# Adding the bias row to x on GpSimd during the projection phase instead of during the filter

## The diff under test

The bias of chunk k is added as soon as its transposes are done (x of that chunk is no longer read by the normalisation), ahead of the feed-forward of chunk k-1 in the order of POOL's program. The first phase gets all 16 additions of `biasrow`, and the filter phase keeps only the last feed-forward addition. DVE's last stage waits for the feed-forward additions instead of the bias additions.

```diff
             def add_biases(k):
 
-                at = x[:, ds(k * 2, 2), :]
-                nc.gpsimd.tensor_tensor(at, at, biasrow[:, :].unsqueeze(1).to_broadcast([P, 2, D]),
-                                        ALU.add).then_inc(biases_added, 1)
+                pool.wait_ge(xT_mm[KH - 1], k + 1)
+                for u in range(2):
+                    at = x[:, chunk_tiles(k, 2 * u, 2), :]
+                    nc.gpsimd.tensor_tensor(at, at, biasrow[:, :].unsqueeze(1).to_broadcast([P, 2, D]),
+                                            ALU.add).then_inc(biases_added, 1)
 
             clear_T(range(8, G // GS))
             pool.wait_ge(biasrow_done, 1)
-            with pool.Fori(0, CHUNKS - 1) as k:
-                add_ffn(k)
-            with pool.Fori(0, 2 * (CHUNKS - 1)) as k:
-                pool.wait_ge(ffn_added[1], CHUNKS - 1)
+            add_biases(0)
+            for k in range(1, CHUNKS):
                 add_biases(k)
-
+                pool.wait_ge(biases_added, 2 * k)
+                add_ffn(k - 1)
+            pool.wait_ge(biases_added, 2 * CHUNKS)
             add_ffn(CHUNKS - 1)
-            for u in range(2):
-                pool.wait_ge(ffn_added[u], CHUNKS)
-                add_biases(2 * (CHUNKS - 1) + u)
...
             y_low(1, 1)
-            dve.wait_ge(biases_added, 2 * CHUNKS)
+            for u in range(2):
+                dve.wait_ge(ffn_added[u], CHUNKS)
```

## What the kernel has to compute

```python
# x: (2, 2048, 256) f32; D_IN = D_PROJ = D_OUT = 256; MEM = 40
def _L0_attn_ref(xn, W1, bias1, W2, bias2, memory_weights):
    p = jnp.matmul(xn, W1) + bias1
    p = _fsmn_memory(p, memory_weights)      # causal filter over 40 time steps, per feature
    return jnp.matmul(p, W2) + bias2         # plus memory_weights[0] times the sum of the rest

def _L0_ffn_ref(xn, weight, alpha, bias):
    w_eff = ternary_quantize(weight) * alpha
    return jnp.einsum('bsd,od->bso', xn, w_eff) + bias

xn = _layernorm(x)
x = x + _L0_attn_ref(xn, ...) + _L0_ffn_ref(xn, ...)
```

## The kernel as it stood

| | us |
|---|---|
| median of 3 runs | 133.44 (133.36 to 133.66) |
| profiled execution, its own time | 134.48 |
| span of its profile | 132.7 |
| DVE busy | 117.6 (89%) |
| PE busy | 113.7 (86%) |
| POOL busy | 82.4 (62%) |
| ACT busy | 67.7 (51%) |
| share of DVE in the chain that ended last | 66% |
| DVE busy from 43.3 to 49.4 us (6.1 us) | 5.96 |
| PE busy from 73.6 to 90.0 us (16.4 us) | 16.40 |

### Profiler output for the unedited kernel

The page is one execution under the profiler, slowest core; times in us unless marked ns, Lnnn a source line. Parts: engine busy times, 40 slices in busy tenths (PEclk is TensorE's granted clock), DMA queues, the critical chain, the costliest instruction groups (busy, mean ns, idle before and its releaser), DMA issues.

```text
span 132.7 us, 2444 instructions
## 1 busy us (share of the span) xinstructions
PE 113.7 (86%) x786; PEld 102.1 (77%) x786; DVE 117.6 (89%) x226; ACT 67.7 (51%) x149; POOL 82.4 (62%) x76
## 2 busy tenths in 40 slices
PE   6815998965999999999999999999609859899991
PEld 6805876754887786959999999999509849699990
DVE  0779959899999999978749999999999999999991
ACT  4171614716978888788233332253064176677500
POOL 8783799980254352608399999999925005677700
PEclk9996589999999999999999999999995999999999
DMA  3998104996999000000000000000000003444577
GB/s 117 253 320 178 38 0 98 332 294 105 158 189 196 11 0 0 0 0 5 0 0 0 5 0 0 0 5 0 2 0 0 0 0 105 138 160 162 201 253 254
DMA packets 26941, 11.87 MB, mean 89 GB/s; under 512 B 17546, under 2 KB 26932, under 8 KB 26932
## 3 DMA queue, kind: packets, MB, share of 16 engines
q1 hardware_dynamic: 26932, 11.76, 34.4%
HBM read 7.46 MB, written 4.29 MB: 89 GB/s over the span
## 4 chain that ended last, share of the span: by engine, by line
DVE 66%; PE 22%; DMA 4%; issue 3%; ACT 2%; SPq 1%; ACTq 0%; DVEq 0%
DVE late L600 15%; DVE p L609 9%; DVE p L510 9%; DVE stats L463 6%; DVE lo L504 5%; DVE xn L519 4%; DMA W<-in_L_attn_W_dram 4%; DVE newt L483 3%; DVE late L597 2%; PE pT_ps L723 2%; PE o_ps L847 2%; PE pT_ps L724 2%; DVE p L186 2%; PE o_ps L852 2%; DVE x L671 2%
## 5 line engine op out<-in xcount | busy, mean ns | idle before, releaser
L274 POOL TENSOR_TENSOR x<-x,ffn 128x512 f32 (+1 forms) x16 | 20.8, 1317 | 22.8 <-ACT ffn L347 22.7
L811 PE MATMUL y_ps<-p,T 128*128 128x128 f32 x256 | 30.9, 283 | 4.2 <-ACT T L420 4.2
L811 PEld LDWEIGHTS y_ps<-p,T 128*128 128x128 f32 x256 | 30.2, 199 | 4.5 <-ACT T L420 4.4
L280 POOL TENSOR_TENSOR x<-x,biasrow 128x512 f32 (+1 forms) x16 | 25.5, 1629 | 0.2 <-POOL x L274 0.2
L510 DVE STREAM_TRANSPOSE p<-pT_ps 128x512 f32<-128x512 f32 x16 | 17.0, 1134 | 3.4 <-PE pT_ps L731 3.4
L600 DVE SCALAR_TENSOR_TENSOR late<-ends,taps,late 128x756 f32<-128x756 f32 (+5 forms) x12 | 19.8, 1724 | 0.0
L420 ACT ACTIVATE T<-y_ps 128x512 f32 (+1 forms) x16 | 9.5, 595 | 17.3 <-PE y_ps L811 17.3
L609 DVE STREAM_TRANSPOSE p<-T 128x512 f32<-128x512 f32 x16 | 16.8, 1072 | 0.0
L742 PE MATMUL o_ps<-wT,hi 128*128 128x256 f32 x64 | 16.1, 290 | 0.2 <-ACT wT L388 0.2
L723 PE MATMUL pT_ps<-hi,W1h 128*128 128x512 f32 x32 | 14.4, 449 | 2.2 <-ACT hi L340 2.2
L743 PE MATMUL o_ps<-wT,lo 128*128 128x256 f32 x64 | 15.4, 279 | 0.0
(11 more groups left out here) (87 smaller groups left out, 230.3 us busy)
## 6 DMA issues: line engine op xcount, KB each, us to landing
out_dram<-x SPq DMA_DIRECT2D x15, 256.0 KB, 2.2
x<-n_L_attn_input_data_dram SPq DMA_DIRECT2D x7, 512.0 KB, 6.7
T<-padded_taps SPq DMA_DIRECT2D x8, 256.0 KB, 5.1
x<-n_L_attn_input_data_dram SPq DMA_DIRECT2D x2, 256.0 KB, 2.9
W<-in_L_attn_W_dram SPq DMA_DIRECT2D x2, 256.0 KB, 4.4
ffn<-in_L_ffn_weight_dram SPq DMA_DIRECT2D x1, 256.0 KB, 5.6
out_dram<-x SPq DMA_DIRECT2D x2, 128.0 KB, 2.1
biases<-in_L_attn_bias_dram SPq DMA_DIRECT2D x1, 128.0 KB, 5.7
```

What stands on the lines that cost most here:

```text
L274: nc.gpsimd.tensor_tensor(at, at, ffn[u][:, :].rearrange("p (t c) -> p t c", t=2), ALU.add).then_inc(ffn_added[u], 1)
L280: nc.gpsimd.tensor_tensor(at, at, biasrow[:, :].unsqueeze(1).to_broadcast([P, 2, D]), ALU.add).then_inc(biases_added, 1)
L811: last = mm(y_ps[s % 2][:, g * B * NB:(g + 1) * B * NB], T[:, i * (SLOTS * GS) + s * GS + g, lag, :, :].rearrange("p q j -> p (q j)"), mov ...
```

## On the chip

The kernel now needs 2.8% more time.

| | before | after |
|---|---|---|
| median, us | 133.55 (133.36 to 133.97, 4 runs) | 137.11 (136.73 to 138.26, 4 runs) |
| ratio to before, 95% interval | | 1.0276 (1.0210 to 1.0343) |
| span of the profile, us | 132.7 | 135.3 |
| DVE busy, us | 117.6 | 114.3 |
| POOL busy, us | 82.4 | 76.3 |

A forecast was written before the change was run, and what follows sets the result against it. DVE was taken to bound the first phase and, held up by POOL, the filter phase. Its terms summed as 133.4 + 14.3 - 7.5 = 140.2 us; it predicted 140.0 us, range 136.0 to 143.0.

The forecast's parts named there:

- two mechanisms: Filter phase: DVE freed of bias additions, 7.5 us gained; first phase: Newton operations wait for POOL's bias additions, 14.3 us lost.
- the size of the cost in the first phase: First phase: it ends 14.3 us later, from 10.4 us over four chunks and about 3.9 us at the start.
- DVE bounds the first phase: First phase: a 6.15 us chunk keeps DVE nearly always busy; its small Newton operations come last and release ACT's normalisation.
- Two Newton operations more per chunk wait for an addition: First phase: newton_b and newton_c each wait for a 1.28 us bias addition, 2.6 us per chunk, 10.4 us for four.
- At the start POOL is never idle: Start of POOL's additions: four more bias additions ahead of its work, so the Newton chain at 31.9 pays about 3.9 us.
- The filter phase gives back 7.5 us: Filter phase: late needs some 6 us instead of 19.8; half 1 is turned at about 97.5 instead of 105.0.
- The third phase is unchanged: After the turn of half 1: the prediction's sum has no term for this stretch.
- The strongest other side: First phase: Newton operations pass back to back between two POOL additions, its pace stays, 126 us; chance of faster 0.12.

## Afterwards

### Why the prediction was right on the direction, and where it was too high

It forecast slower, 140.0 us in a range of 136.0 to 143.0; 137.11 us was measured. Its two mechanisms are the ones that the runs show. The step that missed is the size of the cost in the first phase: 14.3 us in its sum, 11.0 measured.

**The main cause.** The Newton chain is the four small operations in a row by which DVE refines 1/std of a chunk (`newton_a`, `newton_b`, `newton_c`, `shifts`). After the change the two bias additions of a chunk fall into the middle of it, and `newton_b` and `newton_c` each wait until one of them is over: on 128x4 elements they took 1.22 and 1.19 us after the change, against 0.16 us for `newton_b` before, where it found POOL idle. A chunk takes 8.18 us instead of 6.15, and with the start the filter begins 10.99 us later (counted from POOL's first addition), of which 7.46 us come back, since the filter phase is rid of the additions. With the same additions moved to where DVE takes statistics (and in POOL's order behind the feed-forward of the chunk before), the kernel took 126.00 us, against 137.11 with the change and 133.55 to 133.95 before.

- *DVE bounds the first phase, so that what lengthens its small operations lengthens the phase.* Right. What came on top in the chunk (2.03 us) stood on DVE in `newton_b` and `newton_c`, and the chunk's length followed it.
- *Two Newton operations more per chunk wait for an addition, at 2.6 us, four times, so 10.4 us.* Right in kind, too large: this term was mis-sized. It charged two whole additions of 1.28 us. But an operation starts 1.25 us (48.38 to 49.63) and 1.22 us after the one ahead of it, where it was some 0.20 us before; what is added is the difference, 1.05 + 1.02 us. Measured 8.18 - 6.15 = 2.03 us a chunk, and 8.0 us for the four (the first of them took 8.04 us).
- *At the start POOL is never idle, and the Newton chain of the fourth chunk pays 3.9 us.* Right in kind, too large in the same way: three links waited, 1.09 to 1.21 us each, where they took 0.16 to 0.17 before. From POOL's first addition to the end of this chain, at DVE's next operation, it was 32.58 - 26.85 = 5.73 us before and 34.71 - 25.97 = 8.74 after, so 3.0 us. Four bias additions (5.08 us) stand ahead of POOL's other work there, as foreseen.
- *The filter phase gives back 7.5 us: `late` in some 6 us instead of 19.8, half 0 turned beside the filter, the turn of half 1 right behind the last slot.* Right: 7.46 us, though `late` took 7.43 us. That error cost nothing, since DVE then waited 3.54 us for the eighth slot. Without any bias addition the kernel took 126.56 us and had the same stretch (30.10 against 30.09 us).
- *The third phase is unchanged.* Right: 27.72 and 27.67 us.
- *The strongest other side, that Newton operations slip through back to back between two additions (126 us).* It did not happen beside the additions in any chunk; a single `newton_a` slipped through, in the fourth (0.17 us). The prediction gave as its reason that no operation with two sources in SBUF that met POOL in the trace before suggested it. That reading was too wide: eight Newton operations of the second and third chunk ran in 0.16 us each beside POOL's TENSOR_SCALAR and its clearing of T. It held for POOL's additions, which are what counts here. The time that this side names was reached in another way, with the additions moved out of the chain.

With the measured terms the sum is 133.55 + 11.0 - 7.46 = 137.1 us.

That it is a matter of instructions and not of data is shown by the bias additions cut into halves: as much data, 0.70 us from one Newton operation to the next instead of 1.25, and 134.91 us in place of 137.11. That neither price hides the other is shown by the additions made in both phases, 146.22 us.

The Trainium skill, "SBUF — State Buffer", in its section "SBUF: two separate sides", describes the pair of ports that VectorE shares with GpSimd as an exclusive lock, taken also by a VectorE operation with two inputs in SBUF beside a GpSimd operation that reads SBUF: whoever starts first has it for the whole instruction, and "the other fully blocks". The trace agrees: a 128x4 operation of 0.16 us took 1.22 us beside additions of 1.26 us, and 0.66 us beside additions of 0.70 us. That the wait is this lock and nothing else about POOL's two-source instructions isn't separately shown here.

### What to carry to other kernels

Before moving work of GpSimd to a phase in which it has idle time, look at which small VectorE operations run there: a chain of dependent operations on a few elements, each reading two operands in SBUF, paid up to one whole GpSimd addition per link here, whatever its own size. What counts is how many links on the critical path meet one: 11 links of 0.16 us cost 11.0 us, while 14 far longer operations in the filter phase, freed of the same additions, gave back 7.46 (they became 14.4 us shorter in all, but then the filter on PE set the end of the phase). The same 16 additions cost nothing measurable beside statistics, transposes and subtractions that read PSUM, so a semaphore wait that places them is worth more than the choice of the phase (126.00 against 137.11 us). If they can't be placed, shorter GpSimd instructions make each wait shorter, though more links then meet one (134.91 us).

### What the runs showed of the hardware beyond what was expected

DVE's operations are held or not held by kind, not by size. In the kernel before, DVE's subtraction from PSUM (L504, 128x512) took 0.67 to 0.69 us and its transposes out of PSUM (L510) 1.11 to 1.16 us in all 16 instances of each, whether POOL was adding or idle; a subtraction of the same size with both sources in SBUF (L643) took 1.76 us beside an addition and 0.69 us after the change, with POOL idle. A one-source operation from SBUF is held as well: the two `const` operations (TENSOR_SCALAR, 128x2 elements) took 0.65 and 1.31 us beside the bias additions before the change, and 0.28 us each with POOL idle after it.

Which POOL instruction holds DVE up depends on DVE's operation too. Before the change, the four Newton operations of the second chunk ran freely beside a POOL TENSOR_SCALAR, and those of the third beside the clearing of T, but the two operations that follow these (`xn`, one source in SBUF) did not, as the timelines of POOL and DVE show:

```profile
14.20 1.57 POOL L258 TENSOR_SCALAR wneg<-ffn,delta 128x512 f32<-128x512 f32 x1 [3.05 <-ACT delta L376]
14.84 0.16 DVE L483 SCALAR_TENSOR_TENSOR newt<-rinv 128x4 f32<-128x4 f32 x1
...
21.45 5.43 POOL L249 MEMSET T<- 128x1024 f32 x6
23.86 0.16 DVE L483 SCALAR_TENSOR_TENSOR newt<-rinv 128x4 f32<-128x4 f32 x1
...
24.65 3.65 DVE L519 TENSOR_SCALAR xn<-x,rstd,shift 128x256 f32<-128x256 f32 x2
```

The first of those two took 2.38 us, from 24.65 to 27.03, nearly all of it beside the clearing, where the shortest of its kind took 0.40 us. The second was held until POOL's first addition was over: it ended 1.45 us after that addition began, and so it did in the profiled executions of the change (3.87 us for the two), with the additions beside the statistics (4.29) and with additions in both phases (3.31). In the one without bias additions both got through earlier, in 1.65 us, although the program is the same up to there. That is 2.0 of the 2.3 us by which this execution had its first slot nearer to POOL's first addition (38.28 us, against 40.58 before). A difference of some 2 us between executions can thus come from this place alone, whatever the change.

The section "SBUF: two separate sides" of the page "SBUF — State Buffer" in the Trainium skill limits the wait of a VectorE operation with two inputs in SBUF to GpSimd operations that read SBUF. With the clearing of T, which reads nothing, the trace agrees (0.16 us). With the TENSOR_SCALAR it differs, since that one does read SBUF and the Newton operations beside it took 0.16 us; the measurement decides, with the reserve that the ends of POOL's spans are rough, and that in the kernel with the moved additions one 128x4 operation at the start of a POOL TENSOR_SCALAR took 0.55 us.

The POOL instructions give up little in these meetings: a pair of bias additions took 2.52 us with Newton operations of 128x4 in between, and 2.54 us without. Beside the operations on `late` of 128x126 to 128x756 elements, one took 1.64 us.
